# A transformer decoder on one core: the weights of two of its phases are laid out turned, in pieces, in device memory

## The chip, the cores and the metric

The kernel runs on one core of one Trainium2 chip. The metric is device time in microseconds, the median of several executions. The core has five engines with queues of their own: PE (TensorE, matrix products; PEld is its loading of weights), ACT (ScalarE), DVE (VectorE), POOL (GpSimd) and SP (SyncE, which here issues the DMAs). They meet at semaphores only. SBUF is the memory on the chip; PSUM is eight banks of 128 x 512 fp32, into which PE writes.

## The reference

A decoder stack of two layers on x (16 batches of 100 rows, 512 features), with a layer norm after each residual sum:

```python
x = _layernorm(x + _L0_attn_ref(x, ...))            # latent attention
x = _layernorm(x + _L0_xattn_ref(x, ctx, ...))      # cross attention, 361 keys
x = _layernorm(x + _L0_ffn_ref(x, ...))             # signed feed-forward
x = _layernorm(x + _L1_attn_ref(x, W_K, W_Q, W_V, W_O))   # causal self attention
x = _layernorm(x + _L1_xattn_ref(x, ctx, mask))     # attention to a memory
x = _layernorm(x + _L1_ffn_ref(x, w_fc, w_proj))    # quantised feed-forward
```

The two that the change touches:

```python
def _L0_ffn_ref(x, up_weight, down_weight, up_scale, down_scale, output_scale):
    hidden = relu(einsum('bsd,hd->bsh', x, sign(up_weight)) * up_scale)      # up_weight (2048, 512)
    return einsum('bsh,dh->bsd', hidden, sign(down_weight)) * down_scale * output_scale

def _L1_attn_ref(x, W_K, W_Q, W_V, W_O):                                     # W_K, W_Q, W_V (16, 128, 512)
    k, q, v = (einsum('ihd,bpd->biph', W, x) for W in (W_K, W_Q, W_V))
    attn = softmax(causally_masked(q k^T) / sqrt(128))
    return einsum('df,bqf->bqd', W_O, flat(attn v))                          # W_O (512, 2048)
```

The quantised feed-forward needs both its weights quantised first: for each block of 64 weights, 16 scales are tried and the one with the least squared error is kept. That work has no part in the chain of layers until the last one.

## The kernel before

The program is a list of phases, each with a written-out order of work for every engine: `m1` and `kv` (latent attention, and the keys and values of the cross attention), `ga` (cross attention), `fs` (signed feed-forward, `ffn`), `mh` (self attention, `mha`), `me` (memory attention) and `fq` (quantised feed-forward, `ffn` again). A phase begins when the stores of the one before have landed; SP starts its first weight loads earlier (`early`).

Products in fp32 are made of a high part (`copy_hi`, ACT rounds to the fast format, L161) and a low part (`sub_lo`, DVE subtracts the high part from the source, L164): three products each in `mm3` (L168 to L170), two where the weights are signs alone.

**Pieces of weights.** A weight must lie in SBUF with its contracted axis on the partitions. In device memory it lies the other way round. So it comes in pieces of 128 x 512 (256 KB), each loaded by SP to a quarter of one of two raw buffers (`load_piece`, L1993 and L2424), turned on PE in four 128 x 128 transposes to a PSUM bank (`turn_piece`, L2071 and L2528), and from the bank ACT makes the high part (`piece_hi`) and, in `mh`, DVE the low part (`piece_lo`); in `fs` ACT writes the signs (L2160) and there is no low part. A raw quarter is loaded again when the piece in it has been used (`more_pieces`). PE has one free bank for pieces in `mh` (`aux_bank`), which the turned rows of x use too, so each transpose waits until the bank's last user has been read by ACT and DVE (`aux_free`).

**The signed feed-forward.** 16 rows of x come in, two in flight, and are turned; four make a group of 400 columns. Slot m of 64 makes one block of 128 hidden features of a group (`up`) and, two slots later, adds its part to the output (`down`). Of 32 pieces six are made before the first slot; the others in slots 0 to 13, mostly two each. SP's order at the start: rows 0 and 1, small loads, the quantiser's first load, the loads that replace pieces 0 and 1 (each waits for ACT to have used the piece before), then rows 2 to 5 with a piece between them.

**The self attention.** 16 heads in four passes of four; each pass has its own q, k, v and o weights (16 pieces), and goes over four groups of 400 columns. Slot n of 64 is one head of one group: PE projects q, k and a part of v for the next, makes the scores of this one, turns and applies the probabilities of the last. Pieces for the next pass are turned in slots 12 to 17, 19 and 20 of every 16 (L2377), two a slot, and for pass 0 before slot 0 (8 pieces) and in slots 0, 1, 3 and 4.

**The quantiser** (`Quantiser`) runs in the gaps of `kv`, `ga`, `fs` and `mh`. In `mh` it does 16 chunks, one in four slots. Of a chunk's 16 trials 13 are on POOL (`pool_trial`: L741, L743, L745, L747), three on DVE; ACT squares each (L822) and DVE sums it (L725). Three buffers of differences go round (`error_free`): POOL waits, before a trial, until the sum of the trial three before is made. DVE starts a chunk with L698 to L708 and closes it with L799 to L815. All steps stand at fixed places of the slots, so ACT, which squares between two copies for PE, waits for POOL at these places.

Of the kernel before, what the change touches and what calls it, by code (L numbers as in the profile page):

```python
# [33 lines left out]
P = 128  # L34
# [6 lines left out]
H = 16  # L41
# [67 lines left out]
def decoder(nc, t, out, stages=6):  # L109
# [1799 lines left out]
    def ffn(ph, signed, src, dst, w_up, w_down):  # L1909
# [64 lines left out]
        w_turned, w_hi = (Signal(f"{ph}_{c}", NP) for c in ("w_turned", "w_hi"))  # L1974
# [12 lines left out]
        def load_piece(m):  # L1987
            piece = order[m]
            if piece[0] == "u":
# [19 lines left out]
        def do_sp():  # L2009
# [48 lines left out]
        def do_pe():  # L2058
# [60 lines left out]
            for m in range(6):  # L2119
                turn_piece(m, bank_of_first[m])  # L2120
            for e in range(4):
                if e >= 2:
                    since(pe, w_done, 2 + e)
                turn_x(e, bank_of_first[6 + e])
            for m in range(NT):
                if m < NS:
                    up(m)
                for k in pieces_in.get(m, []):
# [10 lines left out]
                if m in turns:  # L2139
                    e = turns[m]  # L2140
                    if e < 8:
# [6 lines left out]
        def do_act():  # L2148
# [8 lines left out]

            def piece_hi(m, from_):
                since(act, w_turned, m)
                nc.scalar.activation(target(m, 0), from_[:].rearrange("p (c d) -> p c d", c=4),  # L2160
                                     ACT.Sign if signed else ACT.Copy).then_inc(w_hi.sem, 1)
# [8 lines left out]
            for m in range(6):  # L2170
                piece_hi(m, bank_of_first[m])
            for e in range(4):
                turned_hi(e, bank_of_first[6 + e])
            if signed:
                since(act, scale_made, 0)
            for m in range(NT):
# [19 lines left out]
                if signed:  # L2196
                    for k in pieces_in.get(m, []):
                        piece_hi(k, tail_bank if order[k][0] == "d" else aux_bank)
# [110 lines left out]
        for s_ in (x_in + res_in + out_in + piece_in  # L2309
                   + [w_turned, w_hi, x_turned, x_hi, x_lo, up_full, activated, h_hi, h_lo, used, y_full, y_out,  # L2310
                      tail_turned, added, stats_made, mv_made, eps_added, rstd_made, normed]
                   + ([scale_made] if signed else [w_done, squared])):
# [4 lines left out]
    def mha():  # L2317
# [73 lines left out]
        last_row_before = lambda n: max([3] + [e for k, es in turns_in.items() if k < n for e in es])  # L2391
# [11 lines left out]
        w_turned, w_hi, w_lo = (Signal(f"{ph}_{c}", NP) for c in ("w_turned", "w_hi", "w_lo"))  # L2403
# [12 lines left out]
        def load_piece(m):  # L2416
            p, (kind, h) = m // 16, pieces[m % 16]
            if kind == "o":
                src = t["L1_attn_W_O"].rearrange("(r p) f -> p r f", p=P)[:, :, (GH * p + h) * HD:(GH * p + h + 1) * HD]
                dst = raw_piece[m % PR].rearrange("p (a b) -> p a b", a=4)  # L2420
            else:
                src = t["L1_attn_W_" + kind.upper()][GH * p + h, :, :]
                dst = raw_piece[m % PR]
            sp.dma_start(dst, src).then_inc(piece_in[m % PR].sem, 16)  # L2424
# [11 lines left out]
        def bank_of_first(k):  # L2436

            return (aux_bank, y_bank, z_bank, turn_bank)[k % 4]

        def do_sp():  # L2440
# [25 lines left out]
            more_pieces(first_pieces[0:2])  # L2466
            for e in range(2, 6):
# [3 lines left out]
            more_pieces(first_pieces[2:])  # L2471
# [44 lines left out]
        def do_pe():  # L2516
# [7 lines left out]

            def turn_piece(m, to=aux_bank):
                since(pe, piece_in[m % PR], m // PR)
                for c in range(4):
                    last = nc.tensor.transpose(to[:, c * P:(c + 1) * P], raw_piece[m % PR][:, c * P:(c + 1) * P], ident[:])  # L2528
                last.then_inc(w_turned.sem, 1)

            def aux_free(m, e):

                since(pe, w_lo, m)
                since(pe, x_lo, e)
# [101 lines left out]
            k = 0  # L2636
            for m in first_pieces[0:6]:
                if k >= 4:
                    since(pe, w_lo, m - 4)
                turn_piece(m, bank_of_first(k))  # L2640
                k += 1
            for e in range(4):
                since(pe, w_lo, 2 + e)
                turn_x(e, bank_of_first(k))
                k += 1
# [643 lines left out]
```

## Time and profile before

| | us |
|---|---|
| median of 3 runs | 3038.76 (3036.77 to 3041.06) |
| span of the profiled execution | 3044.2 |
| PE busy | 2771.4 (91%) |
| DVE busy | 1992.8 (65%) |
| POOL busy | 1770.7 (58%) |
| ACT busy | 1670.4 (55%) |
| signed feed-forward, first transpose to last store issued | 1459.3 to 1701 |
| self attention, first load of x to the last matmul | 1703.9 to 2576 |

The span runs from the first to the last instruction of one profiled execution. Busy times are sums over phases with different limits; matmuls overlap one another, so a busy PE need not be at its peak. The granted clock of TensorE is 0.953 of 2.4 GHz in the mean. Most of what is argued below goes by windows of the trace that hold one slot or one chunk.

### The profile page before, as it was taken

The page shows a single profiled execution, that of the slowest core. Times are in us where ns is not written, and L with a number is a line of the kernel's source. Part 1 is how long each engine was busy: PE and PEld are TensorE (multiplying, and loading weights), DVE is VectorE, ACT ScalarE, POOL GpSimd, SP SyncE. Part 2 cuts the span into 40 slices and gives each one's busy share as a digit, 9 for nine tenths or more (in the row PEclk, how much of TensorE's full clock was granted, in tenths as well). Part 3 has the DMA queues.
Part 4 walks back from the last instruction along what each step waited for, and adds up shares of the span by engine and source line. Part 5 has one row for each costly group of instructions (what it writes and reads, how often), then busy time and mean ns, then how long its engine had stood idle before and what let it go on. Part 6 is the DMA issues. An engine that isn't in the chain of part 4 may idle for free.

```text
span 3044.2 us, 48639 instructions
## 1 busy us (share of the span) xinstructions
PE 2771.4 (91%) x16178; PEld 2476.4 (81%) x16178; DVE 1992.8 (65%) x3921; ACT 1670.4 (55%) x4244; POOL 1770.7 (58%) x2193
## 2 busy tenths in 40 slices
PE   8699999968999999986799789999999996979998
PEld 7588887857888888875699778888898885769998
DVE  5477777756878888886256455656666677764334
ACT  2255555536888888773455355656556553643222
POOL 0277777734776677663236277888888887530000
PEclk9799999988999999998799899999999998889999
DMA  6635554554332333231411322211211112532101
GB/s 208 199 112 167 153 165 141 154 162 137 121 117 95 110 116 116 86 119 58 130 50 51 116 69 78 78 65 53 82 60 62 59 48 62 190 118 82 33 28 33
DMA packets 215432, 310.81 MB, mean 102 GB/s; under 512 B 47350, under 2 KB 112930, under 8 KB 213074
## 3 DMA queue, kind: packets, MB, share of 16 engines
q1 hardware_dynamic: 215186, 307.70, 31.9%
q8 instruction: 133, 2.18, 0.3%
q14 instruction: 113, 0.93, 0.1%
HBM read 211.27 MB, written 96.37 MB: 101 GB/s over the span
## 4 chain that ended last, share of the span: by engine, by line
PE 62%; POOL 12%; DVE 12%; issue 6%; ACT 4%; DMA 3%; SPq 0%; POOLq 0%; ACTq 0%; DVEq 0%
PE bank L168 12%; PE bank L169 12%; PE bank L170 12%; PE bank L1621 3%; PE bank L1562 2%; PE bank L1605 2%; POOL me_rl L3192 2%; POOL mh_quant_d L747 2%; PE bank L1026 1%; PE bank L2586 1%; PE bank L2084 1%; PE bank L2085 1%; DVE ga_e L1845 1%; PE bank L1595 1%; PE bank L2101 1%
## 5 line engine op out<-in xcount | busy, mean ns | idle before, releaser
L747 POOL TENSOR_TENSOR mh_quant_d<-mh_quant_a,mh_quant_d 128x512 f32<-128x512 f32 x208 | 274.1, 1318 | 17.4
L822 ACT ACTIVATE mh_quant_d<-mh_quant_d 128x512 f32<-128x512 f32 x256 | 161.8, 632 | 123.4 <-POOL mh_quant_d L747 123.0
L725 DVE TENSOR_REDUCE mh_quant_err<-mh_quant_d 128x8 f32<-128x512 f32 x256 | 173.6, 678 | 53.2 <-ACT mh_quant_d L822 51.5
L741 POOL TENSOR_SCALAR mh_quant_d<-mh_quant_a 128x512 f32<-128x512 f32 x208 | 138.9, 668 | 118.6 <-DVE mh_quant_err L725 74.8
L2303 POOL TENSOR_TENSOR fq_var<-fq_mv,eps_ln 100x1 f32<-100x1 f32 x16 | 3.7, 231 | 315.6 <-DVE fq_mv L2246 315.6
L1605 PE MATMUL bank<-ga_eT,ga_v 128*128 128x400 f32 (+1 forms) x384 | 168.7, 521 | 11.8 <-DVE ga_zl L1792 11.8
L1562 PE MATMUL bank<-ga_xt,ga_wqh 128*128 128x400 f32 x512 | 177.9, 410 | 1.6 <-DVE ga_xt L164 1.6
L1756 ACT ACTIVATE ga_e<-ga_e,ga_nm 100x361 f32<-100x361 f32 x256 | 152.7, 596 | 42.7 <-DVE ga_nm L1851 40.6
L780 POOL TENSOR_TENSOR ga_quant_d<-ga_quant_a,ga_quant_near 128x512 f32<-128x512 f32 x128 | 165.4, 1292 | 13.4 <-DVE ga_quant_err L725 2.9
L1752 ACT ACTIVATE ga_e<-ga_e,ga_rs 100x361 f32<-100x361 f32 x256 | 152.5, 596 | 18.6 <-DVE ga_rs L1833 18.6
L1879 POOL TENSOR_TENSOR ga_qrs<-ga_qms,minus_half 100x4 f32<-100x4 f32 x64 | 69.0, 1078 | 158.5 <-DVE ga_qms L1786 158.5
L1845 DVE SCALAR_TENSOR_TENSOR ga_e<-bank,ga_qrs,ga_mask 100x361 f32<-100x361 f32 x256 | 151.0, 590 | 12.5 <-PE bank L170 11.7
L743 POOL TENSOR_SCALAR mh_quant_d<-mh_quant_d 128x512 f32<-128x512 f32 x208 | 137.7, 662 | 17.2
L745 POOL TENSOR_SCALAR mh_quant_d<-mh_quant_d 128x512 f32<-128x512 f32 x208 | 135.7, 653 | 17.2
L1851 DVE TENSOR_REDUCE ga_nm<-ga_e 100x1 f32<-100x361 f32 x256 | 135.5, 529 | 6.7
L1735 ACT ACTIVATE ga_eT<-bank 128x300 f32<-128x300 f32 x256 | 105.8, 413 | 61.6 <-PE bank L1595 60.9
L741 POOL TENSOR_SCALAR kv_quant_d<-kv_quant_a 128x512 f32<-128x512 f32 x78 | 49.1, 629 | 147.7 <-DVE kv_quant_a L708 111.8
L2263 DVE TENSOR_TENSOR fq_v<-fq_v 128x400 f32<-128x400 f32 x64 | 36.8, 576 | 136.6 <-ACT fq_v L2184 136.6
L2184 ACT ACTIVATE fq_v<-bank 128x400 f32<-128x400 f32 x64 | 32.4, 506 | 163.8 <-PE bank L170 163.8
L1562 PEld LDWEIGHTS bank<-ga_xt,ga_wqh 128*128 128x128 f32 x512 | 97.2, 195 | 28.2 <-issue 1.9
L1595 PE MATMUL bank<-ident,ga_e 100*128 100x100 f32 x768 | 109.4, 251 | 6.9 <-ACT ga_eT L1735 6.5
L1164 ACT ACTIVATE kv_e<-bank,kv_nm 128x128 f32<-128x128 f32 x200 | 70.9, 366 | 76.2 <-DVE kv_nm L1270 76.2
(437 smaller groups left out, 10444.1 us busy)
## 6 DMA issues: line engine op xcount, KB each, us to landing
keys_turned<-kv_kt SPq DMA_DIRECT2D x16, 1448.0 KB, 5.9
ga_kt<-keys_turned SPq DMA_DIRECT2D x64, 362.0 KB, 2.9
ga_xt<-x_turned SPq DMA_DIRECT2D x48, 400.0 KB, 4.8
mh_xt<-x_turned SPq DMA_DIRECT2D x48, 400.0 KB, 5.0
kv_rows<-qkv SPq DMA_DIRECT2D x50, 320.0 KB, 3.3
qkv<-m_rows SPq DMA_DIRECT2D x16, 960.0 KB
raw<-x SPq DMA_DIRECT2D x64, 200.0 KB
kv_ctx<-in_ctx SPq DMA_DIRECT2D x32, 256.0 KB, 4.7
```

What stands on the lines that cost most here:

```text
L168: nc.tensor.matmul(ps, wh, xh, start=first, stop=False, skip_group_check=True)
L169: nc.tensor.matmul(ps, wh, xl, start=False, stop=False, skip_group_check=True)
L170: return nc.tensor.matmul(ps, wl, xh, start=False, stop=last, skip_group_check=True)
L725: nc.vector.tensor_reduce(self.of(self.err, i)[:, s, :], self.error(i, s), AX, ALU.add).then_inc(self.summed.sem, 1)
L741: nc.gpsimd.tensor_scalar(e, a[:], 1.0 / SHRINKS[s], MAGIC, ALU.mult, ALU.add).then_inc(made.sem, 1)
L747: nc.gpsimd.tensor_tensor(e, a[:], e, ALU.subtract).then_inc(self.diff.sem, 1)
L780: nc.gpsimd.tensor_tensor(self.d[s % 2][:], a[:], near[:], ALU.subtract).then_inc(self.diff.sem, 1)
L822: nc.scalar.activation(self.error(i, s), self.error(i, s), ACT.Square).then_inc(self.squared.sem, 1)
L1562: last = nc.tensor.matmul(ps, wq[c // 2][:, k, w_], xt[:, k, c % 2, :], start=n == 0, stop=n == 11, skip_group_check=True)
L1605: last = nc.tensor.matmul(out_bank(m)[:, 0:N], v[m % 3][0:kk, c, :], eT[m % 2][0:kk, c, :], start=c == 0, stop=c == 2, skip_group_check=True)
L1756: nc.scalar.activation(E[n % 4][:, 0:S2], E[n % 4][:, 0:S2], ACT.Exp, bias=nm[n % 4][:], accum_out=sm[n % 4][:]).then_inc(exped.sem, 1)
L1845: nc.vector.scalar_tensor_tensor(out=E[n % 4][:, 0:S2], in0=score_bank[n % 2][0:S, 0:S2], scalar=qrs[g % 2][:, hh, j:j + 1], in1=small["ma ...
```

## The change

Before the launch the weights of the two phases are laid out in new arrays on the host (no arithmetic, an order of elements only): each piece turned, and its 256 KB in one block of device memory. Pieces then land in SBUF as the transposes used to leave them in PSUM. In both phases PE's transposes of weights and the signals around them go. ACT makes high parts and signs, and DVE low parts, from the raw quarter in SBUF. In `mh`, where PE's place in its order used to keep a new piece from overwriting weights still in use, ACT now waits for the last product with the old ones. At the start of both phases rows of x come before most of the pieces, in the orders of SP, PE, ACT and DVE. The quantised feed-forward keeps its transposes.

```diff
@@ ffn: load_piece, do_sp
+            if signed:
+                from_ = w_up[piece[1], :, :] if piece[0] == "u" else w_down[piece[1], piece[2], :, :]
...
-            more_pieces(range(2))
+            if not signed:
+                more_pieces(range(2))
             for e in range(2, 6):
                 since(sp, x_turned, e - 2)
                 load_x(e)
-                more_pieces([e])
+                if not signed:
+                    more_pieces([e])
+            if signed:
+                more_pieces(range(6))
@@ ffn: do_pe
-            for m in range(6):
-                turn_piece(m, bank_of_first[m])
+            if not signed:
+                for m in range(6):
+                    turn_piece(m, bank_of_first[m])
             for e in range(4):
-                if e >= 2:
+                if e >= 2 and not signed:
                     since(pe, w_done, 2 + e)
                 turn_x(e, bank_of_first[6 + e])
             for m in range(NT):
                 if m < NS:
                     up(m)
-                for k in pieces_in.get(m, []):
+                for k in pieces_in.get(m, []) if not signed else []:
@@ ffn: do_act
+            def piece_sign(m):
+                since(act, piece_in[m % PR], m // PR)
+                nc.scalar.activation(target(m, 0), raw_piece[m % PR].rearrange("p (c d) -> p c d", c=4), ACT.Sign)\
+                    .then_inc(w_hi.sem, 1)
...
-            for m in range(6):
-                piece_hi(m, bank_of_first[m])
+            if signed:
+                piece_sign(0)
+                piece_sign(1)
...
             for e in range(4):
                 turned_hi(e, bank_of_first[6 + e])
             if signed:
+                for m in range(2, 6):
+                    piece_sign(m)
@@ mha: load_piece, do_sp
-            if kind == "o":
-                src = t["L1_attn_W_O"].rearrange("(r p) f -> p r f", p=P)[:, :, (GH * p + h) * HD:(GH * p + h + 1) * HD]
...
+            sp.dma_start(raw_piece[m % PR], t["L1_attn_W_" + kind.upper()][GH * p + h, :, :]).then_inc(piece_in[m % PR].sem, 16)
...
+        def piece_source(m):
+            from_ = raw_piece[m % PR]
+            return from_ if pieces[m % 16][0] == "o" else from_.rearrange("p (c d) -> p c d", c=4)
...
-            more_pieces(first_pieces[0:2])
-            for e in range(2, 6):
+            for e in range(2, 4):
+                since(sp, x_turned, e - 2)
+                load_x(e)
+            more_pieces(first_pieces[0:1])
+            for e in range(4, 6):
                 since(sp, x_turned, e - 2)
                 load_x(e)
             qz.load(1)
-            more_pieces(first_pieces[2:])
+            more_pieces(first_pieces[1:])
@@ mha: do_pe (turn_piece and aux_free go)
-            k = 0
-            for m in first_pieces[0:6]:
...
             for e in range(4):
-                since(pe, w_lo, 2 + e)
-                turn_x(e, bank_of_first(k))
...
+                turn_x(e, bank_of_first(e))
...
-                if ps:
-                    aux_free(ps[0] - 1, last_row_before(n))
-                    turn_piece(ps[0])
...
-                if ps:
-                    since(pe, w_lo, ps[0])
-                    turn_piece(ps[1])
@@ mha: do_act, do_dve
+            def piece_hi(m):
+                p, (kind, h) = m // 16, pieces[m % 16]
+                since(act, piece_in[m % PR], m // PR)
+                if p and kind == "o":
+                    since(act, y_full, 4 * (BG * p - 1) + 3)
+                elif p:
+                    since(act, projected, item["v", BG * p - 1, 3] if kind == "v" else item[kind, GH * (BG * p - 1) + h])
+                copy_hi(piece_target(m, 0), piece_source(m)).then_inc(w_hi.sem, 1)
...
-            for m in first_pieces[0:6]:
-                piece_hi(m, bank_of_first(k))
...
+            piece_hi(first_pieces[0])
             for e in range(4):
-                turned_hi(e, bank_of_first(k))
...
+                turned_hi(e, bank_of_first(e))
+            for m in first_pieces[1:]:
+                piece_hi(m)
...
-            def piece_lo(m, from_=aux_bank):
+            def piece_lo(m):
                 since(dve, w_hi, m)
-                src = from_[:] if pieces[m % 16][0] == "o" else from_[:].rearrange("p (c d) -> p c d", c=4)
-                sub_lo(piece_target(m, 1), src, piece_target(m, 0)).then_inc(w_lo.sem, 1)
+                sub_lo(piece_target(m, 1), piece_source(m), piece_target(m, 0)).then_inc(w_lo.sem, 1)
@@ on the host
+def turned_weights(feeds):
+    for c in "KQV":
+        w = feeds.pop("L1_attn_W_" + c)
+        feeds["L1_attn_W_" + c] = w.reshape(H, HD, KC, P).transpose(0, 3, 2, 1).reshape(H, P, KC * HD)
+    feeds["L1_attn_W_O"] = feeds["L1_attn_W_O"].T.reshape(H, HD, D)
+    feeds["up_pieces"] = feeds.pop("L0_ffn_up_weight").reshape(HC, P, KC, P).transpose(0, 3, 2, 1).reshape(HC, P, KC * P)
...
```

DVE's order at the start of `mh` changes as ACT's does.

## Rows read from the trace of the kernel before

**Rows 1.** The page's chain that ended last: shares by engine.
```profile
PE 62%; POOL 12%; DVE 12%; issue 6%; ACT 4%; DMA 3%; SPq 0%; POOLq 0%; ACTq 0%; DVEq 0%
```
**Rows 2.** Instructions on the raw buffers: ns min/median/max, starts, forms.
```profile
L2528 PE MATMUL bank<-ident,raw x256: 270/273/476, 1704.1 to 2410.9; 128*128 128x128 f32 x128
```
**Rows 3.** Windows, slots 12, 13, 21, 24: us; busy PE, PEld, DVE, ACT, POOL.
```profile
1889.65:1905.32 15.67, 13.12 (x79) 11.27 (x78) 8.76 (x15) 8.54 (x24) 12.34 (x16) 1.00 0.07 19
1905.32:1917.01 11.69, 11.69 (x79) 11.61 (x77) 10.04 (x20) 8.57 (x24) 8.08 (x10) 1.00 0.15 44
2011.42:2022.26 10.84, 10.84 (x70) 10.81 (x69) 9.27 (x18) 7.28 (x22) 6.39 (x8) 1.00 0.01 2
2045.11:2057.14 12.03, 12.03 (x70) 10.41 (x69) 8.34 (x14) 7.56 (x22) 9.97 (x13) 1.00 0.01 2
```
**Rows 4.** Waits of PE, 1889 to 2450 us: total, times, longest.
```profile
PE bank L2528 <- DVE mh_wql L164: 15.3, 6, 2.5
PE bank L2528 <- DVE mh_wol L164: 7.6, 3, 2.5
```
**Rows 5.** Window of slots 24 to 27 (chunk 6), columns as in rows 3.
```profile
2045.11:2091.22 46.11, 45.98 (x277) 42.50 (x276) 29.90 (x51) 26.82 (x82) 41.23 (x50) 1.00 0.14 48
```
**Rows 6.** Chain that ended last, 2045 to 2092 us, by line.
```profile
by line: POOL mh_quant_d L747 31.1%; POOL mh_quant_d L741 18.2%; POOL mh_quant_d L743 16.8%; POOL mh_quant_d L745 16.0%; issue 14.7%; DVE mh_quant_r L731 1.6%; DVE mh_quant_err L725 1.5%; POOLq L719 0.4%; DVE mh_quant_d L733 0.1%; ACT mh_qu
```
**Rows 7.** Timeline of POOL: start, us, line; [idle before]. First trials of chunks 3, 6, 7, 14.
```profile
1897.43 0.62 POOL L741 TENSOR_SCALAR mh_quant_d<-mh_quant_a 128x512 f32<-128x512 f32 x1
...
2055.59 0.62 POOL L741 TENSOR_SCALAR mh_quant_d<-mh_quant_a 128x512 f32<-128x512 f32 x1
...
2096.39 0.62 POOL L741 TENSOR_SCALAR mh_quant_d<-mh_quant_a 128x512 f32<-128x512 f32 x1 [1.30 <-DVE mh_quant_err L725]
...
2103.84 0.62 POOL L741 TENSOR_SCALAR mh_quant_d<-mh_quant_a 128x512 f32<-128x512 f32 x1
...
2460.85 0.62 POOL L741 TENSOR_SCALAR mh_quant_d<-mh_quant_a 128x512 f32<-128x512 f32 x1
```
**Rows 8.** Waits of POOL: 1897.4 to 2460.8 us, then 2460.8 to 2563.
```profile
POOL mh_quant_d L741 <- DVE mh_quant_err L725: 51.0, 28, 5.0
...
POOL mh_quant_d L741 <- DVE mh_quant_err L725: 0.7, 2, 0.3
```
**Rows 9.** Timeline in the cross attention, 1178 to 1182 us.
```profile
1178.93 1.74 DVE L164 TENSOR_TENSOR ga_wql<-raw,ga_wqh 128x512 fp32r<-128x512 f32 x1
1180.21 0.94 POOL L772 TENSOR_SCALAR ga_quant_near<-ga_quant_a 128x512 f32<-128x512 f32 x1
```
**Rows 10.** Instructions on the raw buffers, as in rows 2.
```profile
L161 ACT ACTIVATE ga_wqh<-raw x16: 612/626/639, 676.2 to 1178.3; 128x512 fp32r<-128x512 f32 x16
L164 DVE TENSOR_TENSOR ga_wql<-raw,ga_wqh x16: 681/876/1756, 676.9 to 1178.9; 128x512 fp32r<-128x512 f32 x16
```
**Rows 11.** Timeline at the start of the self attention.
```profile
1703.88 0.66 SPq L2442 DMA_DIRECT2D raw<-x  x2
...
1711.44 5.23 SPq L2442 DMA_DIRECT2D raw<-x  x4
...
1714.28 0.90 PE L2522 MATMUL bank<-ident,raw 100*128 100x100 f32 x4 [2.20 <-DMA raw<-x]
...
1719.49 0.70 PE L168 MATMUL bank<-mh_xt,mh_wqh 128*128 128x400 f32 x1 [1.41 <-DVE mh_wkl L164]
```
**Rows 12.** Timeline at the start of the signed feed-forward.
```profile
1465.38 0.43 SPq L675 DMA_DIRECT2D fs_quant_w<-in_L_ffn_w_fc  x1
...
1468.67 0.37 SPq L2011 DMA_DIRECT2D fs_x<-x  x1
...
1477.01 0.67 PE L2084 MATMUL bank<-fs_xt,fs_wuh 128*128 128x400 f32 x1 [1.30 <-DVE fs_xt L164]
```
**Rows 13.** Windows of feed-forward slots 0 to 13 and 16 to 19.
```profile
1477.01:1530.00 52.99, 52.99 (x328) 51.29 (x329) 19.09 (x31) 34.17 (x65) 23.32 (x28) 0.96 0.35 119
1535.82:1547.46 11.64, 11.64 (x66) 11.64 (x66) 5.20 (x8) 8.04 (x16) 10.56 (x14) 1.00 0.01 2
```

More of the change, by code:

```diff
@@ L1973, in ffn @@
         piece_in = [Signal(f"{ph}_piece_in{n}", len(range(n, NP, PR)), 16, own=True) for n in range(PR)]
-        w_turned, w_hi = (Signal(f"{ph}_{c}", NP) for c in ("w_turned", "w_hi"))
+        w_hi = Signal(f"{ph}_w_hi", NP)
+        w_turned = None if signed else Signal(f"{ph}_w_turned", NP)
         w_done = w_hi if signed else Signal(f"{ph}_w_lo", NP)
@@ L1988, in load_piece @@
             piece = order[m]
-            if piece[0] == "u":
+            if signed:
+                from_ = w_up[piece[1], :, :] if piece[0] == "u" else w_down[piece[1], piece[2], :, :]
+            elif piece[0] == "u":
                 from_ = w_up[piece[1] * P:(piece[1] + 1) * P, :]
@@ L2140, in do_pe @@
                     e = turns[m]
-                    if e < 8:
+                    if e < 8 and not signed:
                         since(pe, w_done, max(n for k in range(m + 1) for n in pieces_in.get(k, [0])))
@@ L2168, in turned_hi @@
                 copy_hi(xt[g % 2][:, :, 0, cols(j)], from_[:, 0:KC * S].rearrange("p (k s) -> p k s", k=KC)).then_inc(x_hi.sem, 1)
-            for m in range(6):
-                piece_hi(m, bank_of_first[m])
+            if signed:
+                piece_sign(0)
+                piece_sign(1)
+            else:
+                for m in range(6):
+                    piece_hi(m, bank_of_first[m])
             for e in range(4):
@@ L2197, in do_act @@
                     for k in pieces_in.get(m, []):
-                        piece_hi(k, tail_bank if order[k][0] == "d" else aux_bank)
+                        piece_sign(k)
                 if quant_at(m) is not None:
@@ L2402, in mha @@
         piece_in = [Signal(f"{ph}_piece_in{n}", len(range(n, NP, PR)), 16, own=True) for n in range(PR)]
[L2403 removed]
+        w_hi, w_lo = (Signal(f"{ph}_{c}", NP) for c in ("w_hi", "w_lo"))
         head = lambda name: Signal(f"{ph}_{name}", NS)
@@ L2523, in turn_x @@
                 last.then_inc(x_turned.sem, 1)
[L2525 to L2534, printed above, removed]
             def project(c, n):
@@ L2677, in do_pe @@
                 for e in turns_in.get(n, []):
-                    aux_free(max(m for m in range(NP) if slot_of(m) <= n), e - 1)
+                    since(pe, x_lo, e - 1)
                     turn_x(e)
@@ L3271, in shape_tables @@
             "causal": np.triu(np.full((S, S), -1e10 / np.sqrt(HD), np.float32), 1)}
+def turned_weights(feeds):
[4 more added lines that the diff above has]
+    feeds["up_pieces"] = feeds.pop("L0_ffn_up_weight").reshape(HC, P, KC, P).transpose(0, 3, 2, 1).reshape(HC, P, KC * P)
+    feeds["down_pieces"] = feeds.pop("L0_ffn_down_weight").reshape(KC, P, 4, 4, P).transpose(2, 0, 4, 3, 1).reshape(4, KC, P, 4 * P)
+    return {n: np.ascontiguousarray(a) for n, a in feeds.items()}
 def kernel(**inputs):
```

54 lines of the change are left out of this document (11 added, 43 removed).

## The prediction

> **What bounds the kernel now.** Read first the page's chain of waits [rows 1]: 62% of the span hangs on TensorE, 12% each on GpSimd and VectorE. An average over seven phases says nothing of the two that the change touches, so I went to those: the signed feed-forward ("fs", 1459 to 1704 us) and the self attention ("mh", 1704 to 2576 us).
>
> The self attention runs 64 slots, four to each chunk of the weight quantiser that runs beside it. Weight pieces are turned on PE in 8 of every 16 slots, 8 transposes a slot. The table of windows shows it [rows 3]: slot 21 has no piece and takes 10.84 us; slot 13, at the same place in its chunk, has two and takes 11.69 us, PE busy throughout both. Eight transposes therefore cost PE 0.85 us, 0.106 us each (a transpose's 273 ns in [rows 2] is its pipelined length, not its price). Slot 24 takes 12.03 us, slot 12 takes 15.67 us: 3.64 us more, of which 0.85 is transposes and 2.55 a standstill of PE (15.67 less 13.12 busy). The list of waits names it: PE at L2528, the transpose, waits for VectorE's low part of the piece before, 22.9 us in 9 waits [rows 4].
>
> That would make TensorE the bound of this phase. The chain says otherwise for the stretches without pieces: from 2045 to 2092 us it is 82% GpSimd [rows 6]. In that chunk PE is busy 45.98 of 46.11 us [rows 5], but GpSimd needs longer: from the first instruction of the chunk's 13 trials at 2055.59 to that of the next chunk's at 2103.84 is 48.25 us, and it waited for 1.30 us of them alone [rows 7]. GpSimd falls behind PE in chunks without pieces and catches up in those with pieces. So both must be followed, and in this phase the time is GpSimd's work plus GpSimd's waits. Its waits are 51.0 us between 1897.4 and 2460.8 (chunks 3 to 13) and 0.7 us in chunks 14 and 15, where it is the bound already [rows 8].
>
> **The change, part by part.**
>
> *Transposes of the self attention after its start.* 48 pieces in chunks 3 to 13, 192 transposes: 192 x 0.106 = 20.4 us of PE go, and with them the 22.9 us of [rows 4]. PE would then pass a chunk in about the 46.11 us of [rows 5]. GpSimd can't: chunks 3 to 13 take it 2460.85 - 1897.43 = 563.4 us, less 51.0 of waits 512.4, or 46.6 a chunk [rows 7, 8]. What is late next is GpSimd, and the gain is at most its waits, 51.0 us. How many remain lies between none and all; the nearest row is the chunk without pieces, 1.30 us [rows 7], which stands where the next slot with pieces begins, so I take half of it: 0.65 x 11 = 7 us.
>
> *VectorE's low parts.* The subtraction at L164 read a PSUM bank and now reads the raw piece in SBUF, so both inputs are in SBUF. The cross attention does just that with its weights: 681/876/1756 ns against a minimum of 681 [rows 10]. At 1178.93 such an instruction took 1.74 us, since it came behind a running GpSimd instruction, and the next GpSimd instruction took 0.94 us where the same kind takes 0.62 elsewhere in the phase (L741 in [rows 7]) [rows 9]. So each piece costs GpSimd between nothing (no overlap) and the 0.68 us of the VectorE instruction; I take the row, 0.32 us, as GpSimd will hardly ever be idle: 48 x 0.32 = 15.4 us onto the bound. VectorE's own delay hides: it is busy 10.04 of 11.69 us in its fullest slot [rows 3] and 29.90 of 46.11 without pieces [rows 5]. A page speaks against the change here: the Trainium skill ("SBUF — State Buffer", Who interferes with whom) says that a VectorE instruction with two SBUF inputs locks out a GpSimd instruction that reads SBUF, and that the later one blocks until the first is through. [Rows 9] agree that the two hold each other up, but GpSimd lost 0.32 us and not the whole; by the rule in full this term would be 48 x 0.68 = 32.6 us (the third rival).
>
> Chunks 3 to 13 together: -51.0 + 7 + 15.4 = -28.6 us.
>
> *ScalarE.* The same copies in the same places, from SBUF (626 ns [rows 10]); they are already within the 8.57 us that it is busy in slot 13 [rows 3]. The new waits there, for the last use of the old weights in PE, are for work at least a slot old; behind them queue the copies of the keys and of z, then PE's next scores, which would show as PE waiting. Cost nothing; if that cover is gone, up to 0.6 us a piece, inside the rivals.
>
> *Slots 0 to 4.* Eight pieces (32 transposes, 3.4 us) and one standstill like those of [rows 4] (2.55 us): -6 us. GpSimd doesn't bind there yet.
>
> *Start of the self attention.* Now six pieces are turned before the rows of x. The first x is issued at 1703.88; the third, released when the first is turned, at 1711.44, its turn begins at 1714.28 (2.84 us later), and the first projection starts at 1719.49 [rows 11]. New: turn of the first row at 1703.88 + 2.84 = 1706.7, done 0.9 later, third row in at 1710.5, fourth turned about 1712.2, high and low part 1.2 us: projection at 1713.5. -6.0 us. SP is past its other loads by 1706; one piece load stands between rows 3 and 5, behind a part that is made first. The seven later parts take ScalarE and VectorE some 5 us beside the first projection.
>
> *Start of the feed-forward.* The third row was issued at 1468.67, behind a wait for ScalarE's first piece; SP is now ready for it after the quantiser's load, 1465.38 + 0.43 = 1465.8, and the first up-projection at 1477.01 hangs on it [rows 12]. That is -2.9 us, another -0.4 since no piece load stands between rows 3 and 4, and up to 2.5 more as these rows no longer queue behind two pieces of 256 KB. Between -3.3 and -5.8: -4.5 us.
>
> *Slots 0 to 13 of the feed-forward.* 26 pieces, 104 x 0.106 = 11.0 us of the 52.99 in which PE is never idle [rows 13]. ScalarE, busy 34.17 us there, fits into 42 but more tightly; slots without pieces take 2.91 us (11.64 for four, with GpSimd busy 10.56) [rows 13]. I leave 0.5 us to ScalarE: -10.5 us; no gain is the other end.
>
> The last two chunks are GpSimd's, and nothing after them changes. **Sum:** -28.6 - 6 - 6.0 - 4.5 - 10.5 = -55.6 us. The profiled execution's span is 3044.2 us, so 2988.6; the median of the runs is 3038.76, 5.4 below that span, so 2983 us on the scale of the runs.
>
> **The rivals.**
> 1. *GpSimd keeps up.* Its waits go whole and the two engines don't meet: -51.0 in place of -28.6, 2961 us. For it: in 563 us it works 512. Against it: [rows 9].
> 2. *The waits of GpSimd stay.* They come from the order in which VectorE and ScalarE reach the quantiser's steps, not from PE: nothing of the 51.0 goes, the 15.4 is paid, the other terms hold: -27 + 15.4 = -11.6, 3027 us. For it: all these waits are for VectorE's sums. Against: they shrink to 1.30 us in the chunk without pieces.
> 3. *The lock is held in full*, 0.68 us a piece: -51.0 + 7 + 32.6 = -11.4, all told -38.4, 3000 us. For it: VectorE's 1.74 us is just that, seen from the other side.
> 4. *Slower.* VectorE's whole 1.74 us of [rows 9] lands on the chain for each of the 48 pieces, since GpSimd's next trial waits for VectorE's sums behind it: -51.0 + 7 + 83.5 - 27 = +12.5, 3051 us. It decides from (51.0 - 7 + 27) / 48 = 1.48 us a piece. Against: of the low parts in [rows 10] the median is 876 ns.
>
> **How the numbers follow.** Forecast 0.55 with a range of its own of 2970 to 2998; rival 1 0.10, rival 2 0.09, rival 3 0.20, rival 4 0.06. The range 2957 to 3010 holds the forecast and rivals 1 and 3. A measurement of this kernel can tell some 0.2%, 6 us, from no change. Faster by more: 0.55 + 0.10 + 0.20 + most of rival 2, 0.91; within: 0.03; slower: rival 4, 0.06.
>
> **What would show it.** Right: GpSimd's waits of 51.0 us down to about 10; a chunk period of 48 to 49 us everywhere; GpSimd instructions of 0.94 us beside the low parts; PE with small gaps in slots without a transpose; first projections 6 and 4.5 us earlier; 14 feed-forward slots in 42 to 43 us. Wrong: chunks under 46.5 us (rival 1), over 50 us with GpSimd waiting (2) or not waiting (3), PE waiting for ScalarE's copies of the pieces, or a feed-forward held up by late pieces.

## The result, and the profile after

| | before | after |
|---|---|---|
| median of the runs, us | 3038.76 | 3019.68 (3016.16 to 3020.24, 4 runs) |
| span of the profiled execution, us | 3044.2 | 3017.7 |
| ratio of runs on the same chip | | 0.992 (0.9904 to 0.9936) |
| PE, POOL busy, us | 2771.4, 1770.7 | 2734.9, 1790.0 |

Faster by 0.8% by that ratio, and by 0.6% by the two medians: a third to a half of what was forecast (2983), and outside the range (2957 to 3010). By spans the gain is 26.5 us against 55.6. Some 7 us of these 26.5 come from which executions were profiled: the span of the kernel before is 5.4 us above the median of its runs, that of the kernel after 2.0 us below.

The page's chain of waits of the kernel after, shares by engine, the answer to [rows 1]:

```profile
PE 49%; POOL 23%; DVE 14%; issue 7%; ACT 4%; DMA 3%; SPq 0%; POOLq 0%; ACTq 0%; DVEq 0%
```

TensorE gave 13 points of the span back and GpSimd took 11. Where they changed places is in the windows. Columns as in [rows 3]; the three numbers behind POOL's are the granted clock of TensorE, the busy share of the DMA engines and GB/s. Kernel after: slots 12, 13, 21 and 24, feed-forward slots 0 to 13, slot 2, chunks 3 to 13 by slots (12 to 55), and the same chunks by GpSimd's first trials:

```profile
1866.95:1878.98 12.03, 12.03 (x70) 10.41 (x69) 6.44 (x12) 7.54 (x23) 10.02 (x12) 1.00 0.01 1
1878.98:1891.18 12.20, 11.08 (x70) 10.88 (x69) 11.93 (x20) 8.87 (x26) 9.11 (x11) 1.00 0.18 48
1981.30:1995.46 14.16, 11.97 (x70) 11.73 (x69) 12.32 (x23) 8.10 (x24) 13.08 (x16) 0.93 0.12 38
2019.02:2031.04 12.02, 12.02 (x70) 10.40 (x69) 8.86 (x14) 7.53 (x22) 9.97 (x13) 1.00 0.00 1
1473.53:1515.42 41.89, 41.66 (x225) 41.14 (x225) 19.08 (x31) 35.36 (x68) 24.13 (x28) 0.95 0.58 183
1729.58:1746.88 17.30, 7.69 (x53) 7.48 (x54) 10.02 (x16) 9.17 (x26) 15.89 (x19) 0.83 0.19 55
1866.95:2423.38 556.43, 523.30 (x3041) 482.00 (x3040) 379.82 (x618) 332.61 (x973) 486.07 (x570) 0.97 0.20 66
...
1874.73:2434.95 560.22, 527.10 (x3063) 485.18 (x3062) 384.27 (x624) 334.44 (x977) 488.73 (x575) 0.97 0.20 65
```

The kernel before had, for slot 2 and for chunks 3 to 13 by slots and by GpSimd:

```profile
1753.28:1766.56 13.28, 9.22 (x56) 9.03 (x55) 7.25 (x12) 7.37 (x22) 12.20 (x15) 0.78 0.17 52
1889.65:2450.18 560.53, 536.09 (x3234) 493.17 (x3232) 358.50 (x619) 332.43 (x973) 469.37 (x572) 0.98 0.20 65
1897.43:2460.85 563.42, 538.98 (x3249) 495.76 (x3248) 361.36 (x623) 333.35 (x975) 471.28 (x576) 0.98 0.20 65
```

Slot 12 fell from 15.67 to 12.03 us, as it should: no transposes, no standstill. But slot 13 grew (11.69 to 12.20), and slot 21, which never had a transpose, grew from 10.84 to 14.16, 2.2 us of it TensorE standing still. Over chunks 3 to 13 TensorE shed 12.8 us of busy time and the stretch shrank by 4.1. TensorE waits for something new, in the answer to [rows 4] (kernel after, waits of PE, 1867 to 2423 us):

```profile
PE bank L168 <- DVE mh_acc L2813: 25.9, 13, 3.5
PE bank L168 <- DVE mh_acc L2811: 6.9, 4, 3.6
```

Those are VectorE's additions of the output. Ahead of them in its order stand the closing steps of a chunk, VectorE's own trial and a sum: before the longest of these waits, in slot 17, VectorE works with no gap over 0.04 us from 1935.98 us until the addition at 1939.98. It comes late to this work, and in part that hangs on GpSimd: its sums need ScalarE's squares, these need GpSimd's trials, and ScalarE's idle time ahead of L822 rose. Waits of ACT in chunks 3 to 13, first the kernel before, then after:

```profile
ACT mh_quant_d L822 <- POOL mh_quant_d L747: 78.5, 64, 2.8
```

```profile
ACT mh_quant_d L822 <- POOL mh_quant_d L747: 164.7, 108, 2.9
```

How much of TensorE's waits is GpSimd's doing shows in the kernel after with GpSimd's trials cut to two instructions (an experiment below), where 14.4 of the 32.8 us are left:

```profile
PE bank L168 <- DVE mh_acc L2819: 9.6, 4, 2.4
PE bank L168 <- DVE mh_acc L2817: 4.8, 2, 2.4
```

So GpSimd sets most of the pace. The question is why it has not become faster. The answer to [rows 8], 1874.7 to 2434.9 us:

```profile
POOL mh_quant_d L741 <- DVE mh_quant_err L725: 30.1, 21, 1.8
```

GpSimd's waits went from 51.0 to 30.1 us, not to 7; its busy time rose from 471.3 to 488.7. That is -20.9 + 17.4 = -3.5, and the stretch on GpSimd's scale went from 563.42 to 560.22. One of the 21 waits, in the timeline of the kernel after (all engines, in order of time; start, us, engine, line, [idle before]), the answer to [rows 7]:

```profile
1967.92 0.63 ACT L822 ACTIVATE mh_quant_d<-mh_quant_d 128x512 f32<-128x512 f32 x1 [1.58 <-POOL mh_quant_d L747]
...
1968.97 0.57 DVE L164 TENSOR_TENSOR mh_zl<-bank,mh_zh 128x400 fp32r<-128x400 f32 x1 [2.35 <-ACT mh_zh L161]
1969.49 1.04 DVE L164 TENSOR_TENSOR mh_wol<-raw,mh_woh 128x512 fp32r<-128x512 f32 x1
1970.08 1.61 POOL L747 TENSOR_TENSOR mh_quant_d<-mh_quant_a,mh_quant_d 128x512 f32<-128x512 f32 x1
1970.45 1.52 DVE L731 TENSOR_SCALAR mh_quant_r<-mh_quant_a 128x512 uint8<-128x512 f32 x1
1972.00 0.69 DVE L733 SCALAR_TENSOR_TENSOR mh_quant_d<-mh_quant_r,mh_quant_a 128x512 f32<-128x512 uint8 x1
1972.61 0.68 DVE L725 TENSOR_REDUCE mh_quant_err<-mh_quant_d 128x8 f32<-128x512 f32 x1
1973.45 0.62 POOL L741 TENSOR_SCALAR mh_quant_d<-mh_quant_a 128x512 f32<-128x512 f32 x1 [1.76 <-DVE mh_quant_err L725]
```

Read it backwards. GpSimd wants to begin trial 14 at 1971.69, and needs the buffer of trial 11. That one was squared by 1968.55, but VectorE sums it at 1972.61 only: ahead of the sum, in its order, stand the low part of z, the low part of a piece (1.04 us beside a running GpSimd instruction) and VectorE's own trial 13 (1.52 + 0.69). Three buffers leave a lead of two trials, and here one of the two is VectorE's own. So GpSimd has the 3.80 us from 1967.89 to 1971.69 in hand, and the sum is made 5.4 us after the trial's end. The 21 waits recur at the same few places of a chunk. Eleven stand at trial 14, one in every chunk, behind VectorE's trial 13; four stand behind its trials 3 and 8; five stand at trial 5, where the closing steps of the chunk before are ahead of the sum; one is at trial 1.

### The profile page after: what moved, and what is told of

Read it like the earlier page. It is cut to its first block, busy times and chain, and to the rows that moved or that the text cites. A ratio compares the mean times of both kernels' runs of the same rounds, so it can differ in the third digit from the quotient of the medians.

```text
span 3017.7 us, 47826 instructions
## 1 busy us (share of the span) xinstructions
PE 2734.9 (91%) x15794; PEld 2442.4 (81%) x15794; DVE 2017.4 (67%) x3921; ACT 1669.3 (55%) x4244; POOL 1790.0 (59%) x2193
## 4 chain that ended last, share of the span: by engine, by line
PE 49%; POOL 23%; DVE 14%; issue 7%; ACT 4%; DMA 3%; SPq 0%; POOLq 0%; ACTq 0%; DVEq 0%
PE bank L168 9%; PE bank L169 8%; PE bank L170 8%; POOL mh_quant_d L747 6%; PE bank L1621 4%; POOL mh_quant_d L741 3%; POOL mh_quant_d L743 3%; POOL mh_quant_d L745 3%; PE bank L1605 3%; PE bank L1562 3%; POOL me_rl L3171 2%; PE bank L1026 1%; PE bank L1595 1%; PE bank L2091 1%; PE bank L2092 1%
## 5 line engine op out<-in xcount | busy, mean ns | idle before, releaser
L747 POOL TENSOR_TENSOR mh_quant_d<-mh_quant_a,mh_quant_d 128x512 f32<-128x512 f32 x208 | 283.2, 1361 | 17.3
L822 ACT ACTIVATE mh_quant_d<-mh_quant_d 128x512 f32<-128x512 f32 x256 | 161.5, 631 | 229.0 <-POOL mh_quant_d L747 228.6
L1845 DVE SCALAR_TENSOR_TENSOR ga_e<-bank,ga_qrs,ga_mask 100x361 f32<-100x361 f32 x256 | 151.0, 590 | 12.0 <-PE bank L170 11.1
L745 POOL TENSOR_SCALAR mh_quant_d<-mh_quant_d 128x512 f32<-128x512 f32 x208 | 141.0, 678 | 17.2
L743 POOL TENSOR_SCALAR mh_quant_d<-mh_quant_d 128x512 f32<-128x512 f32 x208 | 139.9, 673 | 17.2
L168 PE MATMUL bank<-mh_zh,mh_woh 128*128 128x400 f32 x240 | 91.3, 380 | 40.4 <-DVE mh_acc L2813 31.8
```

Source lines behind the costliest of these rows:

```text
L168: nc.tensor.matmul(ps, wh, xh, start=first, stop=False, skip_group_check=True)
L743: nc.gpsimd.tensor_scalar(e, e, MAGIC + QMAX, MAGIC, ALU.min, ALU.max).then_inc(made.sem, 1)
L745: nc.gpsimd.tensor_scalar(e, e, -MAGIC, SHRINKS[s], ALU.add, ALU.mult).then_inc(made.sem, 1)
L747: nc.gpsimd.tensor_tensor(e, a[:], e, ALU.subtract).then_inc(self.diff.sem, 1)
L822: nc.scalar.activation(self.error(i, s), self.error(i, s), ACT.Square).then_inc(self.squared.sem, 1)
```

## The experiments

Each ratio is to runs of the kernel before on the same chip in the same session. The letters A and B of the theories are each experiment's own. What decides most of them is one stretch, chunks 3 to 13, read by windows and waits:

| kernel | slots 12 to 55, us | PE busy | POOL busy | POOL's waits for DVE |
|---|---|---|---|---|
| before | 560.5 | 536.1 | 469.4 | 51.0 |
| before, four buffers | 559.5 | 536.6 | 467.7 | 50.8 |
| before, light trials | 559.4 | 536.4 | 276.5 | not the bound |
| after | 556.4 | 523.3 | 486.1 | 30.1 |
| after, low parts from PSUM | 542.4 | 515.3 | 468.7 | 33.7 |
| after, sum first | 543.2 | 515.3 | 491.5 | 10.4 |
| after, four buffers | 535.4 | 514.1 | 491.1 | 2.6 |
| after, four buffers, low parts from PSUM | 518.0 | 508.4 | 473.9 | 2.4 |
| after, light trials | 523.1 | 508.7 | 284.0 | not the bound |

The theory after the result: GpSimd's remaining waits are the ring of three buffers, which TensorE's standstills had hidden. The rivals: VectorE's low parts, which hold GpSimd up and come late themselves, make the waits; or TensorE waits for VectorE whatever GpSimd does.

**Which half gained.** The kernel before with the feed-forward's part of the change alone (`ffn` as after, `mha` as before).

> The kernel before with the part of the change in the signed feed-forward alone; the self attention turns its pieces on PE as before. The traces put 14.6 us on that part (first up-projection 3.5 us earlier, slots 0 to 13 11.1 us shorter): 3025 us against 3040 for the kernel before. If the phases exchange time (an earlier self attention that then waits), less than 10 us.

Measured 3025.27 us (3022.46 to 3029.79), ratio 0.9953 (0.9934 to 0.9972). The feed-forward brings what was expected, and the self attention's part only what lies between this and the whole change: 5.6 us by the medians, 10 by the ratios.

**The contention.**

```diff
-                sub_lo(piece_target(m, 1), piece_source(m), piece_target(m, 0)).then_inc(w_lo.sem, 1)
+                lo, hi, from_ = piece_target(m, 1), piece_target(m, 0), piece_source(m)
+                if m >= 16:
+                    from_ = aux_bank[:, 0:P].unsqueeze(1).broadcast_to([P, 4, P])
...
+                sub_lo(lo, from_, hi).then_inc(w_lo.sem, 1)
```

> The changed kernel, but VectorE's low parts of the pieces of passes 1 to 3 of the self attention subtract from a PSUM bank (its old content, so the low parts are not those of the weights; everything else is computed as before), with one input in SBUF as in the kernel before; nothing is turned on PE. Theory A (the lock ate the gain: with both inputs in SBUF VectorE and GpSimd hold each other up, GpSimd's instructions grow by 17.6 us in chunks 3 to 13, and VectorE's lateness makes GpSimd's remaining 30.1 us of waits): both fall, chunks 3 to 13 from 560 to 515 to 525 us, the time to about 2980 us. Theory B (the ring: GpSimd waits because the sum of the trial three before stands behind other work in the orders of ScalarE and VectorE, lock or not): only the 17.6 us go, the waits stay at 25 us or more, about 3003 us.

Measured 3003.57 us (2998.64 to 3010.61), ratio 0.9882 (0.9851 to 0.9913). One group of low parts in chunks 3 to 13, count, total and mean ns, first of the kernel after, then with PSUM as the source:

```profile
L164 DVE TENSOR_TENSOR mh_wkl<-raw,mh_wkh 128x512 fp32r<-128x512 f32 x12 | 11.3, 943 | 0.0
```

```profile
L164 DVE TENSOR_TENSOR mh_wkl<-bank,mh_wkh 128x512 fp32r<-128x512 f32 x12 | 8.3, 689 | 0.0
```

VectorE's instruction is back at its minimum, GpSimd's busy time at that of before (468.7), and its waits are not shorter (33.7): theory B. So contention costs 17 us of GpSimd's time and is not what keeps the waits.

**The ring.** A fourth buffer of differences in the self attention.

```diff
-            self.d = [sb(n(f"d{k}"), wide, F32, ctx) for k in range(3 if self.mixed else 2)]
+            self.d = [sb(n(f"d{k}"), wide, F32, ctx) for k in range(ring_of if self.mixed else 2)]
...
-            return self.d[(16 * i + s) % 3 if self.mixed else s % 2][:]
+            return self.d[(16 * i + s) % self.ring_of if self.mixed else s % 2][:]
...
-                u = 16 * i + s - 3
+                u = 16 * i + s - self.ring_of
```

> The changed kernel with four buffers of differences in the self attention instead of three, so that GpSimd waits for the sum of the trial four before. Theory A (lock): GpSimd's instructions stay as long as they are and the waits are made by VectorE's lateness; a fourth buffer moves little, 3010 to 3020 us. Theory B (ring): the waits (30.1 us in chunks 3 to 13, 18.3 us in chunks 0 to 2) go nearly whole, chunk period 47.5 to 49 us everywhere, time 2975 to 2990 us.

Measured 2987.6 us (2986.88 to 2989.2), ratio 0.9828 (0.9806 to 0.9849): theory B. GpSimd's waits in its chunks 3 to 13, and the window of slots 12 to 55:

```profile
POOL mh_quant_d L742 <- DVE mh_quant_a L709: 2.6, 3, 1.4
...
1861.45:2396.89 535.44, 514.05 (x3042) 473.96 (x3040) 381.30 (x621) 330.75 (x973) 491.05 (x569) 0.98 0.21 68
```

No wait for a sum is left, and with that the stretch comes near the forecast: 538.95 us from the first trial of chunk 3 to that of chunk 14, where the prediction had 563.4 - 28.6 = 534.8.

**The order.** The three buffers stay; VectorE sums before it makes its own trial.

```diff
+                    if 0 <= k - 4 < 16:
+                        qz.sum_up(i, k - 4)
                     if 0 <= k - 2 < 16 and k - 2 in qz.on_dve:
                         qz.dve_unit(i, k - 2)
-                    if 0 <= k - 4 < 16:
-                        qz.sum_up(i, k - 4)
```

> The changed kernel, three buffers, but in the self attention VectorE makes the sum that GpSimd waits for ahead of its own trial of the same place, not behind it (1.4 us of its own work less in front of the sum). Theory B: the waits behind VectorE's own trials (about 1.2, 1.3 and 1.8 us, three in a chunk with pieces, one without) fall to a third, 10 to 20 us off, 3000 to 3010 us. Theory A: no change, 3015 to 3022 us.

Measured 3003.34 us (3001.63 to 3006.05), ratio 0.988 (0.9857 to 0.9902): theory B. GpSimd's waits:

```profile
POOL mh_quant_d L741 <- DVE mh_quant_err L725: 10.4, 8, 2.1
```

Moving two instructions of VectorE behind the sum takes two thirds of the waits away. With both edits:

> The changed kernel with both: four buffers of differences, and VectorE sums a trial before it makes its own. Theory A (the two remedies take away the same waits of GpSimd, 30.1 us in chunks 3 to 13, of which four buffers leave 1.3): no more than 3 us from 2987.6 us, the time with four buffers alone. Theory B (the order of VectorE also costs in another way, by the squares that it holds up): 2970 to 2980 us.

Measured 2989.95 us (2987.95 to 2994.77), ratio 0.9831 (0.9817 to 0.9846): the two remedies take away the same waits, as theory A has it.

**The ring without the change.** The same four buffers in the kernel before.

> The kernel before with four buffers of differences in the self attention in place of three; its transposes stay. Theory A (in the kernel before TensorE's transposes and GpSimd bind in turn, so that the ring alone can free only what TensorE leaves: its 64 slots take 560.5 us in chunks 3 to 13, and 11 chunks of 46.1 us with 20.4 us of transposes and 22.9 us of standstills are 550): 3022 to 3034 us, so that the change is worth 35 to 45 us once the ring has four buffers. Theory B (the ring costs both kernels the same, and the change is worth some 18 us at either depth): 3003 to 3009 us.

Measured 3030.17 us (3029.61 to 3031.22), ratio 0.9952 (0.9936 to 0.9969): theory A's size, at another place than it gave. Chunks 3 to 13 kept their 560 us, and GpSimd's waits stayed:

```profile
POOL mh_quant_d L742 <- DVE mh_quant_err L726: 41.3, 19, 3.9
POOL mh_quant_d L742 <- DVE mh_quant_a L709: 9.5, 7, 1.4
```

Of the 15.6 us between the two spans half lies in slots 0 to 11, which took 150.8 us in place of 158.5, and 4.5 us behind slot 55. So in chunks 3 to 13 neither remedy works alone: the change brings 4 us, the ring 1, both together 25. (The same slots of the unchanged self attention took 558.6 us in the run with the feed-forward's part alone, so 1 us is within the scatter and 4 little more.)

**TensorE's side.** GpSimd's trials in the self attention cut to two instructions, in both kernels.

```diff
+            if self.light:
+                nc.gpsimd.tensor_scalar(e, a[:], SHRINKS[s], 0.0, ALU.mult, ALU.add).then_inc(made.sem, 1)
+                pool.wait_ge(made.sem, made.at(i, (s, 0)))
+                nc.gpsimd.tensor_tensor(e, a[:], e, ALU.subtract).then_inc(self.diff.sem, 1)
+                return
```

> The kernel before, with GpSimd's trials of the self attention cut from four instructions to two (scale, then subtract; the rounding and the clipping are left out, so the weights of the last layer are quantised otherwise than in the reference). GpSimd is then no bound. Theory A (TensorE binds: 550 us for chunks 3 to 13 in place of 563, and some 10 us less in the last two chunks): 3008 to 3020 us. Theory B (the time of these chunks hangs on the order of VectorE and ScalarE, whatever GpSimd does): 3030 us or more.

> The changed kernel with the same two-instruction trials in the self attention (quantised otherwise than in the reference). Theory A (without GpSimd as the bound the transposes are worth what TensorE spent on them, 20.4 and 22.9 us in chunks 3 to 13 beside some 27 us elsewhere): 60 to 70 us below the kernel before with the same trials, 2945 to 2955 us. Theory B (TensorE finds another wait in the place of the transposes, VectorE's or ScalarE's work on the pieces, whatever GpSimd does): no more than 30 us below it.

Measured 3026.09 us (3022.05 to 3028.61), ratio 0.9937 (0.9914 to 0.996), without the change, and 2964.91 (2962.88 to 2967.93), ratio 0.9739 (0.9721 to 0.9756), with it: 61.2 us between them, theory A. But both are above the times expected (3008 to 3020, 2945 to 2955), and for the first the windows say why. Chunks 3 to 13 of the kernel before with light trials, and then with the change:

```profile
1878.82:2438.18 559.36, 536.43 (x3234) 494.03 (x3232) 337.73 (x621) 325.84 (x973) 276.49 (x286) 0.98 0.20 65
```

```profile
1853.44:2376.54 523.10, 508.69 (x3041) 469.28 (x3040) 351.19 (x621) 325.98 (x973) 284.00 (x286) 0.99 0.22 70
```

In the kernel before GpSimd could lose 41% of its work and the stretch stayed where it was. TensorE bound there, with its waits at the transposes, at 559 us: its 536.4 us of work and these 22.9 us of waits are the whole stretch (kernel before with light trials):

```profile
PE bank L2534 <- DVE mh_wql L164: 15.3, 6, 2.5
PE bank L2534 <- DVE mh_wol L164: 7.6, 3, 2.5
```

**Contention at four buffers.**

> The changed kernel with four buffers of differences, and with the low parts of passes 1 to 3 subtracted from a PSUM bank's old content in place of the raw piece (so its output is not the reference's). With four buffers the changed kernel took 0.983 of the kernel before (2987.6 us). Theory A (GpSimd binds there, and what the 48 low parts take from it with two SBUF inputs, 13 to 17 us, is on the path): 2970 to 2976 us. Theory B (TensorE's own waits for VectorE, 21.3 us in chunks 3 to 13 of that run, stay whatever GpSimd gains): 2984 us or more.

Measured 2969.98 us (2969.78 to 2972.53), ratio 0.9765 (0.9751 to 0.978). Theory A, just under its 2970 to 2976: 17.6 us below four buffers alone, by the medians, for 48 low parts. Slots 12 to 55:

```profile
1859.67:2377.68 518.01, 508.36 (x3041) 468.66 (x3040) 363.32 (x621) 330.34 (x973) 473.87 (x569) 1.00 0.22 71
```

**A better version.** Four buffers, and four of a chunk's 16 trials on VectorE: `on_dve=(2, 6, 10, 14)` in place of (3, 8, 13); then (8, 11, 13, 15).

> The changed kernel with four buffers of differences, and with four trials of each chunk of the self attention on VectorE (2, 6, 10, 14) in place of three. Theory A (with the ring out of the way GpSimd's work alone binds, 47.3 to 50 us a chunk for 13 trials; with 12 it needs some 45.5, and TensorE's 46.1 binds): 11 chunks of 46.5 in place of 49, and 3.5 us less in each of the last two: 2950 to 2965 us. Theory B (a trial on VectorE costs GpSimd as much in contention, or TensorE waits for VectorE instead): 2980 us or more.

> Four buffers of differences and four trials on VectorE, now trials 8, 11, 13 and 15 in place of 2, 6, 10 and 14 (0.977 of the kernel before, 2976 us). VectorE closes a chunk in the second of its four slots; there and in the third it was busy for 11 us of 11.3 to 13.5, and TensorE waited 2.4 us in seven third slots for its adding of the output. Theory A (that crowding is what kept twelve trials from their worth): the waits of TensorE go, 2958 to 2966 us. Theory B (the low parts and the closing steps crowd VectorE there whatever the trials do): 2973 us or more.

Measured 2975.97 us (2973.62 to 2977.24), ratio 0.9773 (0.9756 to 0.979): between the theories, and the fastest kernel here that leaves nothing out. The later trials gave 2995.03 (2991.05 to 2997.81), ratio 0.9841 (0.9825 to 0.9858). That is theory B's "2973 us or more" by the number, but B had the place of the trials not matter, and moving them cost 19 us: both theories missed. GpSimd's waits, of the first and then of the second:

```profile
POOL mh_quant_d L742 <- DVE mh_quant_a L709: 20.2, 11, 4.4
POOL mh_quant_d L742 <- DVE mh_quant_err L726: 9.8, 7, 1.4
```

```profile
POOL mh_quant_d L742 <- DVE mh_quant_a L709: 45.3, 11, 6.5
```

As these waits read, with twelve trials GpSimd reaches the end of a chunk early and waits for VectorE to prepare the next (L709), which stands at a fixed place of the slots; with the last trials on VectorE it gets there earlier still, and what it saved is idled away. That is argued and not shown: an earlier preparation was not tried, and of the 21 us between the two spans only 6.3 lie in slots 12 to 55.

## Why the prediction was wrong

By its own steps, in us of the profiled executions:

| step | forecast | measured |
|---|---|---|
| chunks 3 to 13: waits of GpSimd that stay | 7 | 30.1 |
| chunks 3 to 13: contention on GpSimd | +15.4 | +17.4 |
| chunks 3 to 13, the sum | -28.6 | -3.2 by GpSimd, -4.1 by slots |
| slots 0 to 4 | -6 | -5.7 |
| slots 5 to 11 | nothing | +3.1 |
| start of the self attention | -6.0 | -5.5 |
| start of the feed-forward | -4.5 | -3.5 (-4.5 from the first load of x) |
| feed-forward slots 0 to 13 | -10.5 | -11.1 |
| sum (the chunks by slots) | -55.6 | -26.5, with 0.3 longer behind slot 55 |

**The step that failed** is "How many remain lies between none and all; the nearest row is the chunk without pieces, 1.30 us ..., so I take half of it". 23 of the 29 us that are missing are this term. The row was the wrong neighbour: in a chunk without pieces VectorE has no low part in front of its sums. And nothing in it could be halved. That wait is the one at trial 14, behind VectorE's trial 13, and the kernel before has it in each of the eleven chunks, 1.30 to 1.76 us and 14.8 us in all, pieces or not; here in chunk 3, which has eight:

```profile
1943.63 0.62 POOL L741 TENSOR_SCALAR mh_quant_d<-mh_quant_a 128x512 f32<-128x512 f32 x1 [1.30 <-DVE mh_quant_err L725]
```

In the kernel after it is there eleven times again, 17.1 us, still 1.30 in the chunks without pieces. What [rows 8] named, VectorE's sums, was taken for something that TensorE held up and that would go with it. It was two limits, one behind the other. The light trials show the first: TensorE, with its waits at the transposes, held the kernel before at 559 us, so that GpSimd's 51.0 us of waits were slack. The fourth buffer shows the second: without the transposes the loop of GpSimd's trial, ScalarE's square, VectorE's sum and the next trial holds the kernel after at 556 us. The stretch fell from the one limit to the other, and these lie some 4 us apart. Rival 2, that the waits come from the order of VectorE and ScalarE, was thus the nearest (3027), though it saw them stay whole; what was said for it, "all these waits are for VectorE's sums", was the evidence that mattered, and its sign came: 50.9 us a chunk with GpSimd waiting.

**The evidence stood in the rows.** A ring has a lead that can be counted: the trials that GpSimd still has to make between a trial and the next use of its buffer, 3.5 us each (two, and only one where VectorE's own lies between), against what stands ahead of the sum in VectorE's order. The prediction put the low part's cost on GpSimd's busy time only; that VectorE's longer instruction also sits in the loop was seen in rival 4 alone, at a price for every piece that no run came near.

**TensorE's own limit** was also mis-sized, with no effect on the sum. By the prediction's rows it is 11 x 46.11 + 20.4 + 22.9 = 550.5 us; the light trials measured 559.4. The missing 9 to 10 follow five of the nine standstills. Kernel before, slots 15, 16 and 52, each with eight transposes (after POOL's time the granted clock):

```profile
1928.70:1941.60 12.90, 12.90 (x78) 11.21 (x77) 6.77 (x13) 7.72 (x23) 11.65 (x16) 1.00 0.53 169
1941.60:1958.82 17.22, 14.67 (x79) 12.23 (x77) 9.96 (x16) 8.61 (x24) 14.66 (x19) 0.90 0.16 48
2397.79:2416.18 18.39, 15.84 (x79) 13.11 (x78) 9.97 (x16) 8.61 (x24) 15.75 (x20) 0.81 0.09 31
```

Four slots like the second and one like the third were busy 1.8 and 2.9 us longer than the first for as many products: 10 us. The four other standstills left the granted clock at 1.00 and cost 0.2 us each beside their length (13.12 us busy in slot 12).

**What was right.** The contention: 0.32 us a piece was forecast, and 17.2 us over 48 pieces, 0.36, measured with four buffers (491.1 to 473.9). (The 0.62 us against which [rows 9] were read came from the self attention; in the cross attention L772 takes as much in 117 of 128 cases.) By the rule of the Trainium skill ("SBUF — State Buffer", Who interferes with whom) the shared ports are an exclusive lock, and the engine that comes later blocks; worked out for a whole VectorE instruction it would be an estimated 0.68 us a piece here. That the two hold each other up the traces confirm, the whole they do not, at least as a mean over all pieces. The slots of the feed-forward and the two starts came within 1 us. In the table the start of the feed-forward counts 1.0 us that the phase began later (first load of x at 1460.33 us in place of 1459.33). The up to 2.5 us there, for rows that queue behind pieces, had no row; from the third row's issue to the first product the kernel after needs 1.2 us less (8.34 to 7.10). The answers to [rows 11] and [rows 12], timeline of the kernel after:

```profile
1466.43 6.11 SPq L2014 DMA_DIRECT2D fs_x<-x  x4
...
1473.53 0.67 PE L2091 MATMUL bank<-fs_xt,fs_wuh 128*128 128x400 f32 x1 [1.29 <-DVE fs_xt L164]
...
1699.25 0.67 PE L168 MATMUL bank<-mh_xt,mh_wqh 128*128 128x400 f32 x1 [1.30 <-DVE mh_xt L164]
```

The rows of x go out one behind the other, with no piece between, and the first products wait for the last turned row.

**Slots 0 to 4** gave 5.7 us, as forecast; slots 5 to 11, for which the prediction had nothing, took 3.1 us more. Windows of the two stretches, kernel before, then after:

```profile
1731.17:1799.09 67.92, 59.29 (x339) 52.74 (x337) 33.36 (x58) 38.59 (x113) 48.94 (x62) 0.90 0.21 68
1799.09:1889.65 90.56, 85.10 (x514) 79.43 (x513) 55.78 (x100) 52.07 (x154) 71.23 (x87) 0.96 0.23 81
```

```profile
1711.05:1773.24 62.19, 52.20 (x306) 46.81 (x305) 32.38 (x54) 37.48 (x111) 46.61 (x56) 0.92 0.21 69
1773.24:1866.95 93.71, 86.08 (x515) 79.95 (x513) 60.33 (x105) 52.46 (x156) 75.69 (x92) 0.96 0.24 83
```

"GpSimd doesn't bind there yet" held to slot 4 and not to slot 12. With four buffers slots 5 to 11 took 85.6 us in the kernel before and 86.4 in the kernel after, so that in both the ring of three costs 5 us or more there. Within slots 0 to 4 gains and losses cancel in part: slot 1 fell from 10.13 to 7.42 us and slot 2 rose from 13.28 to 17.30. In slot 2 TensorE waits 9.6 us for a turned row of x; ScalarE's copy of it stands behind squares of trials that GpSimd, at the start of that slot 13.6 us into chunk 0 in place of 17.1, had not yet made (6.0 us in three waits, 1.9 in one before). TensorE's standstills in slot 2 rose by 5.6 us with full trials (4.06 to 9.61) and by 2.5 with light ones (2.02 to 4.47): about half is GpSimd's, and the rest wasn't taken apart.

## What to carry to other kernels

Before a wait is booked as a gain, name the next thing that would hold the same instruction, and count its lead: the steps that the ring of buffers lets the waiting engine run ahead, against everything that stands in front of the releasing instruction in its engine's order. An engine that waits often is not the bound for that reason; make its work lighter, and if the stretch doesn't shrink, look elsewhere. And where two limits lie close together, a remedy for either alone measures as nothing: here 4 and 1 us, and 25 for both.

## What the runs showed of the hardware

A standstill of TensorE can cost more than its length. In the kernel after, slot 17 holds TensorE up for 3.86 us, and then runs slowly (windows of the slot's end, and the whole slot):

```profile
1938.00:1941.00 3.00, 0.41 (x1) 0.41 (x2) 2.50 (x4) 1.36 (x5) 2.75 (x4) 0.65 0.00 0
1941.00:1944.75 3.75, 3.75 (x12) 3.71 (x12) 2.92 (x3) 2.62 (x7) 3.44 (x4) 0.50 0.27 74
1927.62:1944.75 17.13, 13.27 (x70) 12.74 (x70) 12.31 (x21) 9.45 (x27) 15.91 (x18) 0.83 0.18 47
```

While the engine stood, from 1937.0 to 1940.6, the granted clock fell to half, 1.2 GHz (0.65 in the mean of the first window, 0.50 in the second), and the 70 products of the slot took 13.27 us of busy time where slot 13 took 11.08 for as many. That is 2.2 us on top of the wait. Not every standstill does this: slot 13 has one of 1.12 us at a granted clock of 1.00. Over chunks 3 to 13 it adds up: with light trials TensorE stands still for 14.4 us in place of 33.1, and is also busy for 14.6 us less with the same products (508.69 against 523.30, at a granted clock of 0.99 against 0.97).
